# Softmax attention over 128 query chunks: where value matmuls, bank releases and the split of the maxima are placed

**Profiler page.** The page is one execution under the profiler, slowest core; times in us unless marked ns, Lnnn a source line. Parts: engine busy times, 40 slices in busy tenths (PEclk is TensorE's granted clock), DMA queues, the critical chain, the costliest instruction groups (busy, mean ns, idle before and its releaser), DMA issues. The chain is left out here.

```text
span 4734.2 us, 80747 instructions
## 1 busy us (share of the span) xinstructions
PE 4110.2 (87%) x21172; PEld 1951.4 (41%) x21172; DVE 2870.3 (61%) x5778; ACT 2803.7 (59%) x3421; POOL 3356.3 (71%) x1877
## 2 busy tenths in 40 slices
PE   7569999999999999999999999999999983499991
PEld 4333333333333333333333333333333343499991
DVE  3447666667666666766766777667666644133335
ACT  1226766667666666666666777667666641255550
POOL 0017787777778777877777787778787764788875
PEclk8778999999999999999998999999999995799995
DMA  2331101010101010110101010101010024344433
GB/s 79 124 104 20 19 9 21 9 19 10 19 9 20 9 19 9 21 19 9 21 9 19 9 20 9 20 10 19 10 20 9 9 77 157 123 139 139 139 116 116
DMA packets 145755, 205.72 MB, mean 43 GB/s; under 512 B 43537, under 2 KB 108433, under 8 KB 140177
## 3 DMA queue, kind: packets, MB, share of 16 engines
q1 hardware_dynamic: 127072, 173.76, 13.5%
q0 software_dynamic: 6336, 16.79, 1.1%
q10 hardware_dynamic: 12144, 12.06, 0.7%
HBM read 134.59 MB, written 66.85 MB: 43 GB/s over the span
## 5 line engine op out<-in xcount | busy, mean ns | idle before, releaser
L623 POOL TENSOR_TENSOR probs_low<-probs 128x1024 f16<-128x1024 f32 x1408 | 2636.7, 1893 | 803.2 <-ACT probs L761 799.6
L761 ACT ACTIVATE probs<-s_ps 128x1024 f32<-128x1024 f32 x2048 | 2070.6, 1024 | 656.6 <-PE s_ps L673 652.6
L795 DVE TENSOR_REDUCE unit_max<-m_ps 128x1 f32<-128x512 f32 x2816 | 1799.6, 684 | 510.1 <-PE m_ps L665 483.5
L665 PE MATMUL m_ps<-k_ring,q_stage 48*128 48x512 f32 x3456 | 1134.3, 440 | 261.7 <-DVE unit_max L789 152.3
L673 PE MATMUL s_ps<-q_stage,k_ring 50*128 50x512 f32 x4096 | 1037.1, 488 | 15.5 <-issue 15.2
L673 PEld LDWEIGHTS s_ps<-q_stage,k_ring 50*128 50x128 f32 x4096 | 400.3, 189 | 1020.6 <-ACT probs L761 541.2
L665 PEld LDWEIGHTS m_ps<-k_ring,q_stage 48*128 48x128 f32 x3456 | 535.7, 195 | 623.0 <-DVE unit_max L789 318.1
L789 DVE CUSTOM_DVE_ANT_0 excess<-m_ps,excess 128x512 f32<-128x512 f32 x640 | 442.6, 692 | 571.6 <-ACT excess L748 559.0
L690 PE MATMUL o_ps<-probs,v_full 128*64 128x512 f32 x2560 | 735.7, 654 | 0.0
L748 ACT ACTIVATE excess<-m_ps 128x512 f32<-128x512 f32 x640 | 380.8, 595 | 449.9 <-PE m_ps L665 449.6
L696 PE MATMUL o_ps<-probs,v_parts 128*64 128x512 bf16 x2816 | 594.9, 419 | 0.5 <-ACT probs L761 0.3
(11 more groups left out here) (194 smaller groups left out, 3588.9 us busy)
## 6 DMA issues: line engine op xcount, KB each, us to landing
w_in<-in_W SPq DMA_DIRECT2D x46, 1024.0 KB, 4.9
q_stage<-max_turned SPq DMA_DIRECT2D x2048, 0.5 KB
q_stage<-qs_dram SPq DMA_DIRECT2D x768, 32.0 KB, 1.8
k_ring<-ks_dram SPq DMA_DIRECT2D x96, 128.0 KB, 4.3
slots_dram<-zero_rows SPq DMA_DIRECT2D x24, 512.0 KB, 6.5
rows_e<-slots_dram SPq DMA_DIRECT2D x24, 512.0 KB, 3.9
y_slots_dram<-y_out ACTq DMA_DIRECT2D x23, 512.0 KB, 4.2
qs_dram<-parts SPq DMA_DIRECT2D x16, 512.0 KB, 2.8
```

The lines of the kernel that those rows point to most:

```text
L623: nc.gpsimd.tensor_tensor(probs_low[:, POOL_UNITS.index(t), :, :], probs[:, t, :, :], high_view[:, t, :, :, 1], ALU.subtract).then_inc(poo ...
L665: nc.tensor.matmul(m_ps[:, b % 3, :], q_stage[at:at + SROWS, col:col + P], ring[at:at + SROWS, par, key:key + CHUNK], start=True, stop=Tru ...
L761: nc.scalar.activation(probs[:, t, :, :], s_ps[:, t % 2, :, :], ACT.Exp).then_inc(exp_done, 1)
L795: nc.vector.tensor_reduce(unit_max[:, b, qt, 2 * j + k:2 * j + k + 1], m_ps[:, block_of(t, k) % 3, :], AX.X, ALU.max).then_inc(m_read, 1 + ...
```

**Old kernel.**

| what | value |
|---|---|
| time, median of 3 runs | 4734.73 us (4732.57 to 4735.77) |
| profiled execution: its own time, its span | 4736.03 us, 4734.2 us |
| TensorE matmul busy | 4110.2 us, 87% |
| VectorE, ScalarE, GpSimd busy | 2870.3, 2803.7, 3356.3 us |
| mean granted TensorE clock | 0.920 |
| exponentials, L761 | 2048, mean 1024 ns |
| Relu of a difference block, L748 | 640, mean 595 ns |
| maximum of one block, L795 | 2816, mean 684 ns |

**Task.**

```python
h = _layernorm(x, ln1_g, ln1_b)
q = (h @ Wq).reshape(Bb, Ss, H, Dh)
k = (h @ Wk).reshape(Bb, Ss, H, Dh)
v = (h @ Wv).reshape(Bb, Ss, H, Dh)
scores = jnp.einsum('bqhd,bkhd->bhqk', q, k) / jnp.sqrt(jnp.float32(Dh))
attn = jax.nn.softmax(scores, axis=-1)
ctx = jnp.einsum('bhqk,bkhd->bqhd', attn, v).reshape(Bb, Ss, Dh * H)
x = x + ctx @ Wo
```

**Modification.** It sets new places for the visits (14 in place of 11, at most one to a slot) and for the Relu pairs. TensorE's second block of the unit behind a Relu pair waits for ScalarE's Relu rather than for VectorE's pass. The negated maxima and their rest are made by three GpSimd operations ahead of its third unit of a chunk, in place of two VectorE operations, and the transpose moves from slot 3 to slot 6. TensorE's loop over seven pairs of heads is replaced by a Python loop, so that all 128 chunks stand in its program. The rest of VectorE's new code has no units to act on (DVE_UNITS is empty).

```diff
-VISITS = ((0, 1), (3,), (2, 4), (6,), (5, 7), (9,), (8, 10), (12,), (11, 13), (15,), (14,))
-SLOTS = (10, 12, 14, 15, 16, 18, 19, 20, 22, 23, 24)
+VISITS = ((0, 1), (3,), (2,), (4,), (6,), (5,), (7,), (9,), (8,), (10,), (12,), (11,), (13, 14), (15,))
+SLOTS = (10, 12, 13, 14, 15, 16, 17, 18, 19, 20, 21, 22, 23, 24)
 COPY_SLOT, TURN_SLOT = 8, 11
-RELU_PAIRS = (1, 4, 7, 10, 14)
-FINISH_SLOTS = (0, 1, 2, 3)
+RELU_PAIRS = (2, 5, 8, 12, 15)
+FINISH_SLOTS = (0, 6)
+MAX_PLACE = 2
...
+            def split_max(n):
+
+                pool.wait_ge(max_ready, n)
+                pool.wait_ge(tile_max_done, n + 1)
+                nc.gpsimd.tensor_tensor(neg_max[:, :], no_max[:, :], tile_max[:, :], ALU.subtract).then_inc(max_split, 1)
+                nc.gpsimd.tensor_tensor(max_parts[:, 0, 0:TPC], no_max[:, :], tile_max[:, :], ALU.subtract).then_inc(max_split, 1)
+                pool.wait_ge(max_split, n * 3 + 2)
+                nc.gpsimd.tensor_tensor(max_parts[:, 1, 0:TPC], neg_max[:, :], max_parts[:, 0, 0:TPC].bitcast(F32), ALU.subtract
+                                        ).then_inc(max_split, 1)
+
+            def split_probs(i, more=True):
 
                 for t in POOL_UNITS:
+                    if more and t == POOL_UNITS[MAX_PLACE]:
+                        split_max(i + 1)
...
@@ max_pair, on TensorE
-                    if c * RING_BLOCKS + b > 2:
+                    if k == 1 and (t - 1) % UNITS in RELU_PAIRS and t - 1 != TURN_SLOT and c * UNITS + t > 0:
+                        done = sum(r < t for r in RELU_PAIRS)
+                        pe.wait_ge(excess_ready, it * (PAIR * len(RELU_PAIRS)) + (c * len(RELU_PAIRS) + done))
+                    elif c * RING_BLOCKS + b > 2:
                         pe.wait_ge(m_read, it * (PAIR * RING_BLOCKS) + (c * RING_BLOCKS + b - 2))
...
             chunk(0, 0, True)
-            with pe.Fori(0, HEADS // 2 - 1) as it:
+            for it in range(HEADS // 2 - 1):
                 for c in range(1, PAIR + 1):
                     chunk(it, c, True)
...
@@ finish_max, on VectorE
                 if step == 1:
-                    dve.wait_ge(tile_max_done, n + 1)
-                    nc.vector.scalar_tensor_tensor(max_parts[:, 0, 0:TPC], tile_max[:, :], -1.0, no_max[:, :],
-                                                   ALU.mult, ALU.add).then_inc(high_done, 1)
-                if step == 2:
-                    dve.wait_ge(high_done, n + 1)
-                    nc.vector.scalar_tensor_tensor(max_parts[:, 1, 0:TPC], tile_max[:, :], -1.0,
-                                                   max_parts[:, 0, 0:TPC].bitcast(F32), ALU.mult, ALU.subtract
-                                                   ).then_inc(low_done, 1)
-                if step == 3:
-                    dve.wait_ge(low_done, n + 1)
+                    dve.wait_ge(max_split, n * 3 + 3)
                     nc.vector.transpose(max_turned[:, :, :].rearrange("p r n -> p (r n)"),
                                         max_parts[:, :, :].bitcast(F32).rearrange("p r n -> p (r n)")).then_inc(max_ready, 1)
```

More of the change, by code:

```diff
@@ L60 @@
 FULL_UNITS = (3, 6, 9, 12, 15)
-POOL_UNITS = tuple(t for t in range(UNITS) if t not in FULL_UNITS)
-VISITS = ((0, 1), (3,), (2, 4), (6,), (5, 7), (9,), (8, 10), (12,), (11, 13), (15,), (14,))
-SLOTS = (10, 12, 14, 15, 16, 18, 19, 20, 22, 23, 24)
+DVE_UNITS = ()
+LOW_UNITS = tuple(t for t in range(UNITS) if t not in FULL_UNITS)
+POOL_UNITS = tuple(t for t in LOW_UNITS if t not in DVE_UNITS)
+DVE_PLACES = {}
+VISITS = ((0, 1), (3,), (2,), (4,), (6,), (5,), (7,), (9,), (8,), (10,), (12,), (11,), (13, 14), (15,))
+SLOTS = (10, 12, 13, 14, 15, 16, 17, 18, 19, 20, 21, 22, 23, 24)
 COPY_SLOT, TURN_SLOT = 8, 11
-RELU_PAIRS = (1, 4, 7, 10, 14)
-FINISH_SLOTS = (0, 1, 2, 3)
+RELU_PAIRS = (2, 5, 8, 12, 15)
+FINISH_SLOTS = (0, 6)
+MAX_PLACE = 2
 RING_BLOCKS = 2 * UNITS + 1
@@ L484, in softmax_attention @@
         probs = sb("probs", [P, UNITS, 2, CHUNK])
-        probs_low = sb("probs_low", [P, len(POOL_UNITS), 2, CHUNK], F16)
+        probs_low = sb("probs_low", [P, len(LOW_UNITS), 2, CHUNK], F16)
         no_max = sb("no_max", [P, TPC])
+        neg_max = sb("neg_max", [P, TPC])
         excess = sb("excess", [P, CHUNK])
@@ L503, in softmax_attention @@
         s_done, exp_done, pv_done = sem("s_done"), sem("exp_done"), sem("pv_done")
-        pool_low_done = sem("pool_low_done")
+        pool_low_done, dve_low_done = sem("pool_low_done"), sem("dve_low_done")
         m_done, m_read, excess_ready = sem("m_done"), sem("m_read"), sem("excess_ready")
-        unit_set, tile_max_done, high_done, low_done, max_ready = (
-            sem("unit_set"), sem("tile_max_done"), sem("high_done"), sem("max_low_done"), sem("max_ready"))
+        unit_set, tile_max_done, max_split, max_ready = (
+            sem("unit_set"), sem("tile_max_done"), sem("max_split"), sem("max_ready"))
         rows_in = sem("rows_in")
@@ L617, in split_v @@
                 pool.sem_inc(v_ready, 1)
-            def split_probs(i):
+            def split_max(n):
[7 more added lines that the diff above has]
+            def split_probs(i, more=True):
                 for t in POOL_UNITS:
+                    if more and t == POOL_UNITS[MAX_PLACE]:
+                        split_max(i + 1)
                     pool.wait_ge(exp_done, i * UNITS + (t + 1))
-                    nc.gpsimd.tensor_tensor(probs_low[:, POOL_UNITS.index(t), :, :], probs[:, t, :, :],
+                    nc.gpsimd.tensor_tensor(probs_low[:, LOW_UNITS.index(t), :, :], probs[:, t, :, :],
                                             high_view[:, t, :, :, 1], ALU.subtract).then_inc(pool_low_done, 1)
@@ L631, in _ @@
                 split_v(h, h)
+            pool.wait_ge(unit_set, 3)
+            pool.wait_ge(tile_max_done, 1)
+            nc.gpsimd.tensor_tensor(neg_max[:, :], no_max[:, :], tile_max[:, :], ALU.subtract).then_inc(max_split, 1)
+            nc.gpsimd.tensor_tensor(max_parts[:, 0, 0:TPC], no_max[:, :], tile_max[:, :], ALU.subtract).then_inc(max_split, 1)
+            pool.wait_ge(max_split, 2)
+            nc.gpsimd.tensor_tensor(max_parts[:, 1, 0:TPC], neg_max[:, :], max_parts[:, 0, 0:TPC].bitcast(F32), ALU.subtract
+                                    ).then_inc(max_split, 1)
             split_chunks(0, CHUNKS + 1)
@@ L642, in _ @@
                 ch.leave(HEADS // 2 - 1)
-            split_chunks((HEADS - 1) * CHUNKS + 1, RING)
+            split_chunks((HEADS - 1) * CHUNKS + 1, RING - 1)
+            split_probs(RING - 1, False)
         @block.tensor
@@ L686, in values @@
                         pe.wait_ge(pool_low_done, i * len(POOL_UNITS) + (POOL_UNITS.index(t) + 1))
+                    if t in DVE_UNITS:
+                        pe.wait_ge(dve_low_done, i * (2 * len(DVE_UNITS)) + 2 * (DVE_UNITS.index(t) + 1))
                     first, final = t == VISITS[0][0], t == VISITS[-1][-1]
@@ L691, in values @@
                                                     v_full[:, par, FULL_UNITS.index(t), k, :], probs[:, t, k, :],
-                                                    start=False, stop=False)
+                                                    start=False, stop=final)
                         continue
-                    for n, part in enumerate((high_view[:, t, :, :, 1], probs_low[:, POOL_UNITS.index(t), :, :])):
+                    for n, part in enumerate((high_view[:, t, :, :, 1], probs_low[:, LOW_UNITS.index(t), :, :])):
                         for k in range(2):
@@ L708, in chunk @@
             def chunk(it, c, ahead):
-                it = pe.snap(it) if ahead and c > 0 else it
                 if ahead:
@@ L811, in finish_max, with low, chunk @@
                 if step == 1:
-                    dve.wait_ge(tile_max_done, n + 1)
-                    nc.vector.scalar_tensor_tensor(max_parts[:, 0, 0:TPC], tile_max[:, :], -1.0, no_max[:, :],
-                                                   ALU.mult, ALU.add).then_inc(high_done, 1)
-                if step == 2:
-                    dve.wait_ge(high_done, n + 1)
-                    nc.vector.scalar_tensor_tensor(max_parts[:, 1, 0:TPC], tile_max[:, :], -1.0,
-                                                   max_parts[:, 0, 0:TPC].bitcast(F32), ALU.mult, ALU.subtract
-                                                   ).then_inc(low_done, 1)
-                if step == 3:
-                    dve.wait_ge(low_done, n + 1)
+                    dve.wait_ge(max_split, n * 3 + 3)
                     nc.vector.transpose(max_turned[:, :, :].rearrange("p r n -> p (r n)"),
                                         max_parts[:, :, :].bitcast(F32).rearrange("p r n -> p (r n)")).then_inc(max_ready, 1)
-            def chunk(n, b, ahead=True, finish=True, turn=True, stores=None):
+            def low(i, t, k):
+                dve.wait_ge(exp_done, i * UNITS + (t + 1))
+                nc.vector.tensor_tensor(probs_low[:, LOW_UNITS.index(t), k, :], probs[:, t, k, :], high_view[:, t, k, :, 1],
```

(10 more changed lines are left out.)

**Outcome.** Run time went down by 8.3%.

The changed kernel takes 4345.18 us (median of 4 runs, 4326.94 to 4349.96) against 4735.25 us, a ratio of 0.9167 (95% interval 0.9137 to 0.9196): 390 us less. The profiled execution took 4349.05 us, with a span of 4347.1 us.

A forecast was written before the change was run, and what follows sets the result against it. No engine was taken as full; TensorE sets the pace at heavy visits, ScalarE at light units. Gains of 1.6 and 0.8 us, 2.4 us by 128 chunks, make 307 us, less 20 us: 4450 us predicted, 4350 to 4590 us.

The forecast's parts named there:

- the term for bank waits and slow clock: Attention stage: 2.7 us of each 27.4 us chunk are bank waits and slow-clock matmuls, of which 0.8 us should go.
- one VectorE pass (0.7 us) earlier: Behind Relu pairs: the change frees a bank earlier by one pass of VectorE, 0.7 us.
- the 20 us charged for GpSimd's added work: Whole kernel: GpSimd's added work was to take 20 us off the 307 us gained.
- The term beside it: Attention stage: full visits on Relu units and spread half-size visits, estimated at 24.7 us of a chunk before, 23.1 after.
- The unit sums: Attention stage: longer of TensorE's and ScalarE's time, added unit by unit: 24.7 us of a chunk before, 23.1 after.
- Writing out the loop: TensorE's loop: gives nothing, as the last chunks, already written out, made 176 exponentials in 300 us against 175.
- The prediction's strongest case against itself: Later transpose: 16 DMAs end near the chunk's end; if next chunks wait 3 us more than gained elsewhere, about 5120 us.
- The sign: Whole kernel: faster, with chance 0.92; within 0.2% 0.03, slower 0.05.
- the waits behind the Relu pairs: Attention stage: loads of m_ps waited 1.63 us for VectorE there; the visit right behind took 1.98 us, not 1.08.
- 81.5 us idle time of the loads in 500 us: Attention stage: loads of m_ps waited 81.5 us for VectorE, over 4 us of a chunk, partly overlapped by running matmuls.

**Why the prediction was wrong: the right sign, with the waits for a bank sized too small.**

**The main cause.** The largest single loss that the change takes away is a wait for a bank behind the Relu pairs. TensorE works in order. The second block of the unit behind a Relu pair needed the bank of the pair's differences, which VectorE freed only at the end of its pass, though ScalarE's Relu, before it, was the last to read that bank. That unit's value matmuls and the scores of the next unit stood behind the load. The earlier bank release alone took the time from 4740 to 4467 us, 273 us less: the load came 0.65 us after the Relu's start and not 1.62 us. The waits went with a low clock as well. Before, the granted clock was 0.95 of full speed between 1400 and 2400 us, and behind the first Relu pair of a chunk in the timeline, where the load waited 1.63 us, the next visit ran at half of full speed, 1.2 of 2.4 GHz, and took 1.98 us in place of 1.08 us. With the release alone the stretch had 1.00. Of a stage of 3487 us, 5% lost clock is 174 us at most, if every lost cycle was on the path; so about 100 us of the 273 us or more are the waits themselves.

**The parts share that wait.** With the maxima split on GpSimd and nothing else changed, the kernel took 4735 us. With the new places beside that (and the loop written out) it took 4477 us, 258 us less; the loads of m_ps then stood idle 97.2 us in 1000 us in place of 165.1 us, and the clock was 1.00 in place of 0.96. The release on top gave 131 us more, 4345 us. In the other order the release and the written-out loop gave 317 us (4735 to 4418 us) and the places 72 us. So no part has a worth of its own: what one takes, the next can't take again.

**The step that failed** is the term for bank waits and slow clock. The prediction held 2.7 us of each chunk's 27.4 us to be such losses and expected 0.8 us of them, about 100 us of the time, to go; the bank release was sized in it as "one VectorE pass (0.7 us) earlier". The release measured more wherever it was put in: 273 us (2.1 us of a chunk) into the kernel before, 131 us (1.0 us) as the last part, and 421 us (4777 to 4356 us, with the loop written out) where the places were new and VectorE made the split of the maxima. The load came 0.97 us earlier, more than the pass, because the pass itself began 0.27 us behind the Relu's end, and the clock rose besides. The stage gained 3.0 us of a chunk where 2.4 us were forecast, and the 20 us charged for GpSimd's added work didn't show either (4735 us with that alone). So the time, 4345 us, fell 5 us below the range's lower end of 4350 us.

**The term beside it.** The places were given 1.6 us of a chunk, 205 us, from adding unit by unit the longer of TensorE's and ScalarE's time. They measured 258 us with the moved split, 72 us with moved split and release, and a loss of 1.0% alone (4777 us). The unit sums hold no wait on a bank in an in-order engine, and the runs show that most of what the places gain depends on that wait being there: it is 258 us without the release and 72 us with it. Adding the two terms as if each stood for itself has no ground in the runs. That the total came near says little about its parts: in one order both are a fifth too small (258 and 131 us against 205 and 102 us), while the release alone gave 273 us of the 285 us that were forecast for the whole.

**The part nobody priced.** Moving the split of the maxima to GpSimd was charged 20 us. Alone it changed nothing (4735 us), and undoing it in the changed kernel cost no more than the intervals allow (4356 against 4345 us). But with the new places and no bank release it decided about 280 us: there VectorE's two tiny operations had medians of 1868 and 1319 ns in place of 157 and 733 ns, because they met a GpSimd split of 1.87 us and ended with it. Made as reductions (147 and 152 ns) in the same slots, with the second part of the split left out, they left the kernel at 4497 us against 4777 us; with one-input operations that leave out the same part it stayed at 4764 us. Drawn-out operations make VectorE late behind a Relu pair, which is the same wait again. With the release in place and the split on VectorE their medians were only 377 and 726 ns, so what drawn-out operations would cost beside the release isn't shown.

**What was right.** Writing out the loop was forecast to give nothing, from the equal pace of chunks that already stood written out; with the loop put back the kernel took 4359 us against 4345 us, 0.3% more. The prediction's strongest case against itself was the later transpose, whose DMAs might have kept the next chunk waiting; no such harm shows. In the page of the changed kernel the scores' matmuls had in all 0.9 us of idle time that ended with the DMAs of the maxima:

```profile
L701 PE MATMUL s_ps<-q_stage,k_ring 50*128 50x512 f32 x4096 | 1043.0, 504 | 1.2 <-DMA q_stage<-max_turned 0.9
```

The sign was right as well, and the place: the waits behind the Relu pairs, with the slow visit after them, were named in the prediction. One row was read a little high: of 81.5 us idle time of the loads in 500 us, 79.0 us were for VectorE.

**What to carry to other kernels.**

When an in-order engine waits for a buffer, price everything queued behind that wait, and the clock it may lose, and not only the pass by which the buffer comes free earlier; ask of each buffer who reads it last, and free it on that reader. Parts of a change that act on the same wait don't add: here 273 us (the release), 0 us (the moved split) and a loss of 1% (the places), each alone, made 390 us together, so a part is judged with and without its partners. A tiny operation on VectorE isn't tiny if it can be held by GpSimd's running one; look at its median and its longest duration before moving work around it.

**What the runs showed of the hardware.**

A VectorE operation of 128x4 elements beside GpSimd's splits of 128x1024 (1893 ns) took up to 1909 ns, with two tensor inputs from SBUF (medians 1868 and 1319 ns) as well as with one (TENSOR_SCALAR, medians 1872 and 1327 ns). A negation of the same 128x4 elements as TENSOR_REDUCE, and a second one into a spare tile, took 144 to 157 ns in all 128 chunks. The Trainium skill, "SBUF — State Buffer", section "Who interferes with whom", says that a VectorE operation with two SBUF inputs meets a GpSimd operation that reads SBUF, that tensor_scalar can do so through its two-port mode, and that tensor_reduce on this chip never does; whichever starts first holds the port pair to its end. All three agree with these durations: drawn out, drawn out, and never drawn out.

The granted clock changed with the waits. From 1400 to 2400 us its mean was 0.95 before and 1.00 with nothing changed but the condition of one wait; 0.96 with the moved split alone and 1.00 with the new places (and the written-out loop) beside it; 0.94 with the new places alone. The changed kernel, the fastest, was at 0.97 in the same stretch. Why the kernel with the maxima split on VectorE held 1.00 there and was no faster wasn't settled.
